# Splitting a Softplus around one decay made ahead

**Trace summary.** How to read it: one execution, slowest core, us unless ns; L and a number is a source line. 1 busy time by engine, 2 the same in 40 slices (tenths; PEclk the granted TensorE clock), 3 DMA queues, 4 the chain that set the end, 5 groups by cost and what they waited for, 6 DMA issues and landing times.

```text
span 1258.9 us, 18744 instructions
## 1 busy us (share of the span) xinstructions
PE 1101.0 (87%) x5712; PEld 717.6 (57%) x5712; DVE 1026.0 (82%) x1284; ACT 646.1 (51%) x1150; POOL 1019.3 (81%) x627
## 2 busy tenths in 40 slices
PE   4878988889877978997889998789898999999998
PEld 2445645566555546465755655555675565667654
DVE  2626977988698988979996888986987788979985
ACT  3364536565566346464575546463545645545421
POOL 4053978889899978878899988888889987988883
PEclk9978999989998999999999999989998999999999
DMA  7334674646555774655466685647545777675674
GB/s 271 121 120 150 183 220 160 193 149 199 188 193 195 235 254 164 199 198 179 151 206 215 201 285 179 197 144 233 176 159 180 219 233 268 213 245 190 218 240 147
DMA packets 131683, 247.66 MB, mean 197 GB/s; under 512 B 15456, under 2 KB 15584, under 8 KB 130560
## 3 DMA queue, kind: packets, MB, share of 16 engines
q10 hardware_dynamic: 72576, 132.15, 33.5%
q1 hardware_dynamic: 59008, 114.32, 27.0%
HBM read 238.28 MB, written 8.13 MB: 196 GB/s over the span
## 4 chain that ended last, share of the span: by engine, by line
PE 31%; DVE 14%; issue 9%; ACT 6%; ACTq 1%; DMA 1%; POOL 0%; DVEq 0%; SPq 0%
PE pS L904 11%; DVE unit L702 7%; PE pS L916 6%; PE pY L828 6%; PE pS L852 4%; DVE unit L692 3%; ACT pA L536 2%; PE pS L892 2%; PE pS L863 1%; DVE v L769 1%; DVE conv L728 1%; ACT delta L630 1%; ACT L536 1%; DVE hf L778 1%; DVE gs L741 1%
## 5 line engine op out<-in xcount | busy, mean ns | idle before, releaser
L445 POOL TENSOR_TENSOR unit<-unit,crow 128x1024 f32<-128x1024 f32 x256 | 604.2, 2360 | 109.9 <-ACT state L544 63.4
L536 ACT ACTIVATE pA<-delta,amat 128x512 f32<-128x512 f32 x512 | 352.6, 691 | 290.2 <-DVE unit L702 285.3
L702 DVE TENSOR_TENSOR_SCAN unit<-pA,state,unit 128x512 f32<-128x512 f32 x256 | 322.4, 1276 | 48.4 <-ACT pA L536 20.0
L702 DVE TENSOR_TENSOR_SCAN unit<-pA,unit 128x512 f32<-128x512 f32 x256 | 307.5, 1216 | 49.5 <-ACT pA L536 41.6
L436 POOL TENSOR_TENSOR unit<-du,brow 128x512 f32<-128x512 f32 x256 | 326.2, 1274 | 14.2 <-PE pY L828 11.2
L828 PEld LDWEIGHTS pY<-ident,unit 128*128 128x128 f32 x2048 | 248.4, 145 | 131.2 <-issue 106.5
L828 PE MATMUL pY<-ident,unit 128*128 128x128 f32 x2048 | 292.5, 278 | 16.6 <-POOL unit L445 16.6
L852 PE MATMUL pS<-xnT,win 128*128 128x512 f32 x512 | 249.0, 627 | 38.0 <-DVE hf L778 21.9
L892 PE MATMUL pS<-xhi,wgu 128*128 128x256 f16 x896 | 210.0, 280 | 24.9 <-DVE hf L778 11.1
L904 PE MATMUL pS<-wd,hf 128*128 128x512 f32 x448 | 213.3, 605 | 10.7 <-DVE hf L778 8.9
L892 PE MATMUL pS<-xlo,wgu 128*128 128x256 f16 x896 | 209.5, 280 | 0.0
(11 more groups left out here) (83 smaller groups left out, 790.5 us busy)
## 6 DMA issues: line engine op xcount, KB each, us to landing
brow<-b_rows ACTq DMA_DIRECT2D x252, 256.0 KB, 3.7
crow<-c_rows ACTq DMA_DIRECT2D x252, 256.0 KB, 4.2
wgu<-w_gu SPq DMA_DIRECT2D x112, 256.0 KB, 4.1
wd<-wdn_rows SPq DMA_DIRECT2D x112, 256.0 KB, 4.7
wd<-w_out SPq DMA_DIRECT2D x68, 256.0 KB, 4.9
win<-w_in SPq DMA_DIRECT2D x64, 256.0 KB, 5.2
acc<-x SPq DMA_DIRECT2D x4, 1024.0 KB, 7.3
xin<-x SPq DMA_DIRECT2D x3, 1024.0 KB, 5.0
```

The lines of the kernel that those rows point to most:

```text
L445: pool.tensor_tensor(unit[:, s % UNITS], unit[:, s % UNITS], crow[:, s % CROWS].unsqueeze(1).broadcast_to([P, Q, T]), ALU.mult).then_inc(s ...
L536: act.activation(pA[j][:], delta[:, k % 2, j], ACT.Exp, scale=amat[:, Q * p + j, n:n + 1]).then_inc(s_exp[j], 1)
L702: dve.tensor_tensor_scan(unit[:, s % UNITS, j], pA[j][:], unit[:, s % UNITS, j], first, ALU.mult, ALU.add).then_inc(s_scan[j], 1)
```

**Starting point.**

| | before |
|---|---|
| median of 3 runs | 1257.3 us (1254.83 to 1261.62) |
| profiled execution | 1260.66 us |
| its span | 1258.9 us |
| TensorE matmul busy | 1101.0 us (87%) |
| VectorE busy | 1026.0 us (82%) |
| GpSimd busy | 1019.3 us (81%) |
| ScalarE busy | 646.1 us (51%) |
| TensorE clock granted, mean | 0.964 of full |

**Task.**

```python
xn = layernorm(x)
u, gate = split(xn @ W_in.T)
u = silu(causal_conv(u, conv_w) + conv_b)
dt, B, C = rmsnorm each of split(u @ Wx.T)
delta = softplus(dt @ Wdt.T + dt_bias)
# along the sequence, per channel d and state n:
state = exp(delta * A) * state + (delta * u) * B
y = sum over n of (state * C)
y = (y + u * D_param) * silu(gate)
out = x + y @ W_out.T + (silu(xn @ W_gate.T) * (xn @ W_up.T)) @ W_down.T
```

**Modification.**

- The Softplus of a pair, exp(-|z|) and then ln(1 + that), was one ScalarE job (`soft`) for both tiles. It is now two: `soft` keeps the exponential, and `soft.l`, mostly one half step later, has the logarithm. The job of GpSimd that adds relu(z) (`soft.add`) lies two half steps or more behind the exponential.
- At the start of `soft.l` ScalarE makes the decay of the next half step. It goes into a new SBUF tile `spare` instead of `pA[j]`, so it waits only for the scan that last read `spare`, and the scan reads it from there. This happens for 14 of the 16 pairs; the first two Softplus jobs come before the loop.
- The sums of output products (`DN.a`, `WO.a`, `WP.a`) stand three half steps behind their last product instead of two.
- The slot table is made anew for this: four products in the first half step of a group where there were three, and many jobs of the later pairs some half steps earlier. The last slots (`WE`) and the number of half steps stay.

```diff
-    "DN": (25, 25, 25, 26, 27, 28, 29, 30, 31, 32, 33, 34, 36, 37, 87, 87, 87, 88, 89, 90, 91, 92, 93, 94, 95, 96, 97, 98, 183,
+    "DN": (25, 25, 25, 25, 26, 27, 28, 29, 30, 31, 32, 34, 35, 36, 85, 85, 85, 86, 87, 88, 88, 89, 90, 91, 92, 93, 94, 95, 182,
...
-    "WP": (497, 497, 498, 499, 500, 501, 504, 504, 504, 505, 506, 507,),
-    "WP.a": (503, 503, 509, 509,),
+    "WP": (493, 493, 493, 493, 494, 495, 499, 499, 499, 499, 500, 501,),
+    "WP.a": (498, 498, 504, 504,),
...
-    "soft": (-23, -18, 37, 69, 101, 132, 165, 199, 237, 260, 293, 325, 377, 389, 431, 463,),
-    "soft.add": (-22, -17, 38, 70, 102, 133, 166, 200, 241, 261, 294, 326, 378, 391, 432, 464,),
+    "soft": (-23, -18, 37, 68, 101, 132, 171, 198, 238, 261, 294, 325, 371, 389, 426, 458,),
+    "soft.add": (-21, -16, 39, 70, 103, 134, 173, 200, 240, 263, 296, 327, 373, 391, 428, 460,),
+    "soft.l": (-22, -17, 38, 69, 102, 133, 172, 199, 239, 262, 295, 326, 372, 390, 427, 459,),
...
+def next_decay(h):
+    s, late = divmod(h + 1, 2)
+    return (s + 1, 0) if late else (s, 1)
+
+
+AHEAD = [next_decay(h) for h in SLOT["soft.l"] if h >= 0]
...
+        spare = sb("spare", [P, T])
...
-                if s:
+                if (s, j) in AHEAD:
+                    k0 = AHEAD.index((s, j))
+                    if k0:
+                        s0, j0 = AHEAD[k0 - 1]
+                        act.wait_ge(s_scan[j0], s0 + 1)
+                elif s:
                     act.wait_ge(s_scan[j], s)
-                act.activation(pA[j][:], delta[:, k % 2, j], ACT.Exp,
+                to = spare if (s, j) in AHEAD else pA[j]
+                act.activation(to[:], delta[:, k % 2, j], ACT.Exp,
                                scale=amat[:, Q * p + j, n:n + 1]).then_inc(s_exp[j], 1)
...
                     act.activation(delta[:, i % 2], delta[:, i % 2], ACT.Exp, scale=-1.0).then_inc(s_soft, 1)
+                for i in now(h, "soft.l"):
+                    if h >= 0:
+                        decay(*next_decay(h))
                     act.wait_ge(s_soft, 2 * i + 1)
                     act.activation(delta[:, i % 2], delta[:, i % 2], ACT.Ln, bias=1.0).then_inc(s_soft, 1)
...
-                dve.tensor_tensor_scan(unit[:, s % UNITS, j], pA[j][:], unit[:, s % UNITS, j], first,
+                a = spare if (s, j) in AHEAD else pA[j]
+                dve.tensor_tensor_scan(unit[:, s % UNITS, j], a[:], unit[:, s % UNITS, j], first,
                                        ALU.mult, ALU.add).then_inc(s_scan[j], 1)
```

More of the change, by code:

```diff
@@ L37 @@
 SLOT = {
[5 rows of a table removed]
-    "DN.a": (39, 39, 100, 100, 196, 196, 256, 256, 342, 342, 399, 399, 456, 456, 496, 496,),
-    "DTT": (-28, 80, 232, 372,),
-    "DTT.e": (-27, 81, 233, 373,),
[6 rows of a table removed]
[L52 to L63, removed]
@@ L64 @@
-    "SSM.r": (-30, 78, 228, 370,),
-    "SSM.w": (-30, 78, 227, 369,),
[5 rows of a table removed]
-    "UP.h": (-29, -26, -12, -12, -8, -7, -2, 2, 5, 7, 12, 17, 21, 24, 43, 43, 47, 50, 54, 58, 63, 66, 72, 76, 77, 82, 85, 86,
[4 rows of a table removed]
-    "UP.t": (-30, -27, -13, -13, -9, -8, -3, 1, 2, 6, 10, 15, 20, 23, 42, 42, 46, 46, 53, 54, 61, 62, 71, 75, 76, 81, 84, 85,
[4 rows of a table removed]
-    "UP.v": (-29, -26, -12, -12, -8, -7, -2, 2, 4, 7, 11, 16, 21, 24, 43, 43, 47, 49, 54, 56, 62, 64, 72, 76, 77, 82, 85, 86,
[4 rows of a table removed]
[5 rows of a table added]
+    "DN.a": (39, 39, 98, 98, 195, 195, 254, 254, 338, 338, 392, 392, 450, 450, 492, 492,),
@@ new lines @@
+    "DTT": (-28, 81, 232, 366,),
+    "DTT.e": (-27, 82, 233, 367,),
[6 rows of a table added]
+    "GT.g": (-13, -9, 9, 17, 51, 59, 80, 84, 107, 113, 138, 173, 203, 209, 228, 236, 257, 260, 300, 305, 323, 345, 368, 373,
+        396, 407, 428, 433, 461, 465, 471, 473,),
+    "GT.t": (-14, -10, 8, 16, 50, 58, 79, 83, 106, 112, 137, 172, 202, 208, 227, 235, 256, 259, 299, 304, 320, 343, 367, 372,
+        395, 406, 427, 432, 460, 464, 470, 472,),
+    "HD": (-66, -24, 107, 232,),
+    "LN.r": (-67, -20, 109, 236,),
+    "LN.s": (-70, -70, -69, -68, -32, -29, -26, -23, 96, 99, 102, 105, 224, 227, 234, 235,),
@@ new lines @@
+    "LN.x": (-66, -66, -66, -66, -13, -12, -11, -10, 110, 111, 112, 113, 238, 241, 242, 242,),
+    "SSM": (-38, -37, -36, -36, -35, -34, -33, -32, 74, 74, 74, 74, 74, 74, 74, 75, 222, 222, 222, 222, 222, 222, 222, 223,
+        361, 361, 361, 361, 361, 361, 361, 362,),
+    "SSM.n": (-29, 78, 227, 365,),
+    "SSM.q": (-31, 76, 224, 363,),
+    "SSM.r": (-30, 77, 226, 364,),
+    "SSM.w": (-30, 77, 225, 364,),
[5 rows of a table added]
+    "UP.h": (-29, -26, -12, -12, -8, -7, -2, 2, 5, 8, 12, 17, 21, 24, 43, 43, 47, 50, 55, 57, 62, 65, 70, 72, 76, 80, 81, 85,
[4 rows of a table added]
@@ L86 @@
+    "UP.t": (-30, -27, -13, -13, -9, -8, -3, 1, 2, 6, 11, 15, 20, 23, 42, 42, 46, 46, 53, 54, 60, 62, 69, 71, 75, 79, 80, 84,
[4 rows of a table added]
+    "UP.v": (-29, -26, -12, -12, -8, -7, -2, 2, 4, 7, 12, 16, 21, 24, 43, 43, 47, 49, 54, 57, 61, 63, 70, 72, 76, 80, 81, 85,
[4 rows of a table added]
     "UT": (-61, -61, -61, -61, -60, -60, -59, -58, -57, -56, -56, -55, -54, -53, -52, -52, -51, -50, -49, -48, -48, -47, -46,
         -45, -44, -44, -43, -42, -41, -40, -40, -39, -4, -4, -3, -2, 3, 3, 3, 3, 12, 12, 12, 12, 21, 21, 21, 21, 43, 43, 43,
[10 rows of a table removed]
@@ L98 @@
[L98 to L103, removed]
[10 rows of a table added]
@@ new lines @@
+    "UT.c": (-59, -56, -53, -50, -46, -43, -40, -37, 0, 5, 14, 23, 45, 51, 59, 65, 156, 158, 162, 176, 181, 203, 209, 216, 288,
+        291, 302, 311, 318, 341, 347, 354,),
+    "UT.t": (-57, -54, -51, -48, -44, -41, -38, -35, 2, 11, 16, 26, 47, 54, 63, 70, 158, 162, 167, 178, 184, 205, 212, 220,
+        290, 296, 307, 314, 321, 343, 350, 358,),
+    "UT.u": (-56, -53, -50, -47, -43, -40, -37, -34, 3, 12, 18, 27, 48, 56, 64, 71, 159, 163, 170, 179, 185, 206, 214, 221,
+        291, 297, 308, 315, 322, 344, 352, 359,),
@@ L106 @@
     "WE.a": (522, 522, 522, 524,),
[L107 to L110, removed]
-    "WP": (497, 497, 498, 499, 500, 501, 504, 504, 504, 505, 506, 507,),
-    "WP.a": (503, 503, 509, 509,),
-    "XH": (-60, 88, 241, 382,),
@@ L114 @@
-    "XH.l": (-39, -38, -37, -36, 89, 90, 91, 93, 247, 249, 251, 254, 383, 384, 387, 389,),
-    "XT": (-65, -65, -65, -63, -8, -7, -6, -6, 114, 114, 116, 118, 265, 273, 275, 275,),
-    "XT.e": (-64, -64, -64, -62, -7, -6, -5, -5, 115, 115, 117, 119, 266, 274, 276, 276,),
-    "YB": (37, 40, 69, 72, 101, 102, 133, 134, 165, 166, 197, 199, 229, 231, 261, 264, 293, 294, 325, 326, 360, 364, 389, 392,
-        426, 428, 457, 460, 485, 488, 517, 518,),
-    "YB.y": (39, 42, 71, 74, 103, 104, 135, 136, 167, 168, 199, 201, 231, 233, 263, 266, 295, 296, 327, 328, 364, 367, 391,
[3 rows of a table removed]
@@ L123 @@
-    "Z.e": (-25, -24, -21, -19, 34, 36, 67, 68, 98, 100, 130, 131, 162, 164, 194, 198, 235, 236, 258, 259, 290, 292, 322, 324,
-        375, 376, 386, 388, 427, 430, 460, 462,),
-    "du1": (-21, -16, 40, 72, 104, 135, 168, 202, 245, 263, 296, 328, 380, 395, 434, 466,),
-    "soft": (-23, -18, 37, 69, 101, 132, 165, 199, 237, 260, 293, 325, 377, 389, 431, 463,),
-    "soft.add": (-22, -17, 38, 70, 102, 133, 166, 200, 241, 261, 294, 326, 378, 391, 432, 464,),
-    "ud": (-48, -47, 6, 7, 38, 39, 70, 71, 102, 103, 134, 135, 166, 168, 198, 200, 230, 231, 262, 263, 295, 296, 327, 327, 358,
+    "WO": (139, 139, 139, 139, 140, 141, 142, 143, 147, 147, 147, 147, 148, 149, 150, 151, 268, 268, 268, 268, 269, 270, 271,
+        272, 279, 279, 279, 279, 280, 281, 282, 283, 397, 397, 397, 397, 398, 399, 400, 401, 412, 412, 412, 412, 413, 414, 415,
+        416,),
@@ new lines @@
+    "WO.a": (146, 146, 154, 154, 275, 275, 286, 286, 404, 404, 419, 419,),
+    "WP": (493, 493, 493, 493, 494, 495, 499, 499, 499, 499, 500, 501,),
+    "WP.a": (498, 498, 504, 504,),
+    "XH": (-60, 88, 239, 376,),
+    "XH.l": (-39, -38, -37, -36, 89, 90, 91, 93, 245, 247, 249, 252, 377, 379, 381, 383,),
+    "XT": (-65, -65, -65, -63, -8, -7, -6, -6, 114, 114, 116, 118, 261, 264, 266, 273,),
+    "XT.e": (-64, -64, -64, -62, -7, -6, -5, -5, 115, 115, 117, 119, 263, 265, 267, 274,),
+    "YB": (37, 40, 71, 72, 101, 102, 133, 134, 165, 166, 198, 199, 229, 231, 261, 264, 293, 294, 325, 328, 358, 360, 389, 392,
+        421, 422, 453, 455, 485, 488, 517, 518,),
@@ new lines @@
+    "YB.y": (39, 42, 73, 74, 103, 104, 135, 136, 168, 169, 200, 201, 231, 233, 263, 266, 295, 296, 327, 330, 360, 362, 391,
[3 rows of a table added]
+    "Z.e": (-25, -24, -20, -19, 34, 36, 66, 67, 98, 100, 130, 131, 165, 170, 194, 197, 235, 237, 259, 260, 292, 293, 323, 324,
+        369, 370, 386, 388, 421, 425, 452, 457,),
+    "du1": (-20, -15, 41, 72, 105, 136, 175, 202, 243, 265, 298, 329, 375, 393, 430, 462,),
+    "soft": (-23, -18, 37, 68, 101, 132, 171, 198, 238, 261, 294, 325, 371, 389, 426, 458,),
+    "soft.add": (-21, -16, 39, 70, 103, 134, 173, 200, 240, 263, 296, 327, 373, 391, 428, 460,),
@@ L129 @@
```

(12 more changed lines are left out.)

**Predicted.** No engine is full, so waits between engines set the end. A shorter Softplus stall gives at most 42 us on VectorE, half taken, about 21, everything else nothing: 1236 us, 8 times in 10 between 1218 and 1256.

**After the run.** The kernel needs nearly the same time, 0.38% more.

The changed kernel takes 1263.4 us (median of 20 runs, 1250.8 to 1271.7) against 1257.8 us before (20 runs). The ratio is 1.0038, 95% interval 1.0020 to 1.0055: slower by 0.4%.

The account below looks back on a forecast made before the run.

Parts of the forecast that it names:

- Softplus stall: Loop, 105 to 1165 us: of a 4.0 us scan stall some 3.0 should go at fourteen of sixteen pairs, 42 us at most.
- later sums and closer packing of products: Sums of output products half a step later and output products packed closer: both put at nothing.
- half of it to reach the end: Of 42 us at most on VectorE, about 21 reach the end; PE, 28 us idle in the third stretch, limits part.
- one decay between exponential and logarithm: ScalarE's Softplus: an added decay (0.69 us) cuts the 5.2 us block by the exponential's 1.06; VectorE gets one more scan.
- that no scan holds: The early decay's tile: held by no scan; VectorE's one more scan meanwhile taken at 1.22 us.
- The strongest way to the other side: Later pairs: PE limits, closer product slots hold banks and scans up, stalls change name, 1262 us; slower overall given 0.09.

**Why the prediction was wrong.**

The forecast was 1236 us, from a shorter Softplus stall. The kernel came out at 1263.4 us, slower by 0.4%, outside the range of 1218 to 1256.

**The main cause: the new slot table.** The change came with a new slot table. The prediction put its later sums and closer packing of products "at nothing", without a reason, and did not speak of the many jobs of the later pairs that it moves. This is the step that failed. With the new table alone, Softplus in one job and decays as before, the kernel took 1272.3 us, 14.5 more than before. With the old table and all the rest of the change it took 1253.2 us, 4.6 less than before and 10.2 less than the change. With either code, the table costs 10 to 14 us.

**What it costs it through is TensorE, as far as the traces show.** For the same 5712 products TensorE was busy for 1101.0 us before and 1115.3 us with the table alone, while its idle time hardly moved (157.9 and 155.8 us). The granted clock averaged 0.965 in the runs of before and 0.950 in those of the table alone. With two levels, that is 7% and 10% of the time at half clock. All kernels with the whole new table were at 0.950 to 0.955, those with the old one at 0.962 or more. Within one kernel the two go together as well: of 29 runs of the kernel before on one chip, the fastest (1253.7 us) had a clock of 0.967 and the slowest (1265.3 us) one of 0.959. But no run changed the clock by itself, and the clock alone doesn't set the time: on the new table, the split without the early decay (1259.3 us at 0.955) and the change with its scans kept off the SBUF tile (1256.4 us at 0.954) were no slower than the kernel before; TensorE's idle time there was 146 instead of 157.9 us.

**Where in the table is half settled.** With the old slots from half step 262 on, the change took 1257.1 us, so about 6 us lie there and 4 ahead. Two places are visible. From the start of the last scan to the end it took 21.5 us at a clock of 0.74, against 19.1 us at 0.95 before and 19.2 us at 1.00 with the old late slots. And the state-space projection of the last chunk takes 14.7 us at half clock in the new order and 7.3 us when a gate-and-up job is put ahead of it. That brought 1260.6 us, a gain of 2.8 that its interval doesn't separate from none. The Trainium skill ("TensorE: Matmul & The Clock Gate", section "HAM oscillation — how this bites in real kernels") says that TensorE drops to half clock in a wait between bursts and begins the next one slow; the trace agrees for this block (clock 0.90 while TensorE worked for 3.47 of 6 us, then 0.50). Such a wait doesn't always bring it about: in the kernel before with its projection moved ahead of the gate-and-up job, TensorE sat idle for 3.20 and 0.91 us ahead of it, the clock stayed at 1.00, and the projection took 7.4 us. So what decides between the two is open. The rest of the 10 us isn't assigned to slots.

**The sums, put at nothing, are a gain of 8 on the new table.** With the sums two half steps behind the products again the change took 1271.8 us, 8.4 more: VectorE, in order, waited 55.6 instead of 39.9 us for them. So the rest of the table costs more than its total shows.

**The stall was read rightly, and its size nearly.** The prediction expected the scans' wait for decays to fall by up to 42 us, and half of it to reach the end: 21 us. In the trace it fell from 61.6 to 22.5 us. On the new table, the split and the early decay, with the scans kept off the SBUF tile, brought 1272.3 down to 1256.4 us, 15.9 less. On the old table the wait fell as far (to 23.4 us) and VectorE's idle time from 232.9 to 200.0 us, of which long scans from the tile took back 25. The old table with the scans kept off the tile, to which these numbers point, was not run. But the step "one decay between exponential and logarithm" left out a decay: the split alone already lets the ordinary decay of that half step through. It did 13.0 of the 15.9 us (1259.3 us); the early decay adds 2.9 by the medians, which the intervals don't separate.

**The tile for the early decay was not priced.** The prediction called it a tile "that no scan holds" and took the scan at its usual 1.22 us. The new tile lies in SBUF, and the scan's other input does too. Where a GpSimd instruction ran, the two excluded each other: a scan took 3.28 instead of 1.28 us and GpSimd's next product 2.19 instead of 1.27. In the trace of the change 6 of 14 such scans were long, 9.5 us more in all. With the same scans reading the PSUM bank the kernel took 1256.4 us: the tile costs 7.0 us, more than twice the 2.9 that the early decay brings by the medians. The Trainium skill ("SBUF — State Buffer", section "SBUF: two separate sides") says that VectorE with two SBUF inputs and GpSimd hold a shared port pair as an exclusive lock and the one that comes second blocks fully. The trace agrees: the scan ended 1.08 us after the product that had begun 0.15 us before it. It would have been a rival worth naming, since in the kernel before the decays lie in PSUM and no scan was longer than 1.285 us.

**The sum.** By the medians, step by step: table +14.5, split -13.0, early decay -2.9, its SBUF tile +7.0; together +5.6, from 1257.8 to 1263.4 us. Taken in another order the steps have other sizes (the table 10.2 us when it comes last). Against the forecast of 21 us less, the table accounts for some 14.5 of the 27 us missed, the tile for 7, and the smaller gain of the split and the early decay (15.9 instead of 21) for 5. The strongest way to the other side, closer product slots that hold things up so that the stalls only change their name, at 1262 us, was close in time. In its cause it was right in part: VectorE waited 39 us less for decays, but 20 us more for ScalarE's tanh of the gate-and-up products and 7 more for products to sum, and its whole idle time fell by only 4 us. The sums, though, which hold the banks longer, were a gain.

**What to carry to other kernels.**

When a change comes with a schedule made anew, price the schedule by itself; a table that looks like the old one, moved by a few slots, was worth about as much here as the stall it was made for (10 to 14 against 13 to 16 us). Before a tile is added for one engine, look at which memory the operands of its reader lie in and who else uses that memory at that time: the longest such scan, in the run with the old table, took eight times its usual time (10.47 against 1.28 us). When a wait grows shorter, look where its time went: here most of it came back as other waits. For a block of small products that all engines wait for, read the granted clock of its window: behind dense products it was 1.00, behind a gap 0.50 in one kernel and 1.00 in another.

**What the runs showed of the hardware that was not expected.**

- The scan that is shut out isn't always served after one GpSimd instruction. In the change one went ahead after the first (3.28 us); on the old table, with GpSimd's queue without gaps, one waited through five, 975.45 to 985.92 us, and took 10.47 us where 1.28 is usual.
- GpSimd pays as well: its addition in the Softplus took 2605 ns on average in the change, against 2352 before.
- TensorE stayed at half clock through the whole projection of 32 small products, 14.7 us in which it was busy for nearly all of the time (15.53 of 16 us in the window). With 16 gate-and-up products ahead of it, the projection ran at 1.00 and took 7.3 us. In the kernel before with the projection moved ahead of that job, it ran at 1.00 too, though TensorE had been idle for 3.20 us shortly ahead of it.
